# Expert weights applied to the result rows of each tile instead of in the last sum: a 1-core mixture-of-experts layer

## The edit

Each scattered row carries one more number, the hyperbolic tangent tanh((b-a)/2), written by ScalarE in column 258 of `x1` (`lean`). In the tile loop VectorE makes from it the weight of each row (three more instructions in `place`), and ScalarE multiplies the result rows with it while it copies them from PSUM. The load of tile j waits for these instructions too. The last stage adds two whole groups without weights. The weights' own computation ahead of the tile loop goes, and ScalarE's loop is unrolled by four instead of two.

```diff
@@ dispatch in stage B (GpSimd)
                 def scatter(i):
                     pool.wait_ge(rt, RT * (i + 1))
+                    pool.wait_ge(leaned, i + 1)
@@ stage B, ScalarE
+                def lean(i):
+                    act.wait_ge(rt, RT * i + 5)
+                    A(x1[:].rearrange("p b t c -> p (b t) c")[:, :, LEAN], lead[:], ACT.Tanh, scale=0.5).then_inc(leaned, 1)
...
                         A(hid[:, c, :], X[c % 2][:], ACT.Gelu, bias=b1[:, c:c + 1]).then_inc(gelu_ok, 1)
+                        if has_prev and b == 0 and c == 1:
+                            lean(i - 1)
@@ stage B, VectorE, choose
-                    V.tensor_copy(top2[:, at].rearrange("p (t k) -> p t k", k=TOPK), mx8[:, :, 0:TOPK]).then_inc(rt, 1)
+                    need(dve, leaned, i)
+                    V.tensor_tensor(lead[:], mx8[:, :, 1], mx8[:, :, 0], ALU.subtract).then_inc(rt, 1)
@@ stage C, SyncE, load(j, q)
                     hold(sp, x_turned, j - XB + 1)
-                    hold(sp, dest_ok, j - XB + 1)
+                    hold(sp, shared, 3 * (j - XB + 1))
@@ stage C, ScalarE, before the tiles
-                act.wait_ge(pads_ok, 2)
-                A(ev[:], ev[:], ACT.Exp).then_inc(exps, 1)
@@ stage C, ScalarE, keep_y
+                    act.wait_ge(shared, 3 * (j + 1))
-                    A(yb[:, u], ps_y[u][:, 0:D], ACT.Copy).then_inc(y_kept, 1)
+                    A(yb[:, u], ps_y[u][:, 0:D], ACT.Copy, scale=share[:, q:q + 1]).then_inc(y_kept, 1)
@@ stage C, VectorE, before the tiles
-                V.tensor_tensor(ev[:], t2[:, :, 1], t2[:, :, 0], ALU.subtract).then_inc(pads_ok, 1)
-                dve.wait_ge(exps, 1)
-                then(V.tensor_scalar(den[:], ev[:], 1.0, None, ALU.add))
-                then(V.reciprocal(den[:], den[:]))
-                then(V.tensor_copy(wts[:, :, 0], den[:]))
-                then(V.tensor_tensor(wts[:, :, 1], ev[:], den[:], ALU.mult))
@@ stage C, VectorE, place(j, q)
                     V.scalar_tensor_tensor(dest[:, q:q + 1], xb[:, q, SECOND:SECOND + 1], ex[:, bass.ds(j, 1)],
                                            xb[:, q, TOK2:TOK2 + 1], ALU.is_equal, ALU.add).then_inc(dest_ok, 1)
+                    V.tensor_scalar(even[:, q:q + 1], xb[:, q, LEAN:LEAN + 1], -0.5, 0.5, ALU.mult, ALU.add).then_inc(shared, 1)
+                    V.scalar_tensor_tensor(share[:, q:q + 1], xb[:, q, SECOND:SECOND + 1], ex[:, bass.ds(j, 1)],
+                                           xb[:, q, LEAN:LEAN + 1], ALU.is_equal, ALU.mult).then_inc(shared, 1)
+                    dve.wait_ge(shared, 3 * j + 2)
+                    V.tensor_tensor(share[:, q:q + 1], share[:, q:q + 1], even[:, q:q + 1], ALU.add).then_inc(shared, 1)
@@ stage C, VectorE, combine(g)
                     for k in range(TOPK):
                         if k:
-                            dve.wait_ge(fin, c + G4)
-                        for j in range(G4):
-                            at = (g * G4 + j) * TOPK + k
-                            V.scalar_tensor_tensor(gx(g)[:, j], gy(g)[:, j, k * D:(k + 1) * D], wt[:, at:at + 1],
-                                                   gx(g)[:, j], ALU.mult, ALU.add).then_inc(fin, 1)
+                            dve.wait_ge(fin, c + 1)
+                        V.tensor_tensor(gx(g), gx(g), gy(g)[:, :, k * D:(k + 1) * D], ALU.add).then_inc(fin, 1)
+                    dve.wait_ge(fin, c + 2)
```

More of the change, by code:

```diff
@@ L412 @@
 ROW = D + 8
-TOK2, SECOND = D, D + 1
+TOK2, SECOND, LEAN = D, D + 1, D + 2
 def dispatch(pool, t, x1, slot_u, done):
@@ L478, in delta_and_gate @@
         rl = sb("rl", [P, PT, NEXP]); mx8 = sb("mx8", [P, PT, 8]); mi8 = sb("mi8", [P, PT, 8], U32)
-        ef = sb("ef", [P, PT * TOPK]); oh = sb("oh", [P, PT * TOPK, NEXP])
+        ef = sb("ef", [P, PT * TOPK]); lead = sb("lead", [P, PT]); oh = sb("oh", [P, PT * TOPK, NEXP])
         m_bf = sb("m_bf", [P, PT, NEXP], BF16); m_sum = sb("m_sum", [P, NEXP])
@@ L519, in delta_and_gate @@
         x1_turned, x1_kept, rt_mm = sem("x1_turned"), sem("x1_kept"), sem("router_mm")
-        rt, ranked, carried = sem("route_dve"), sem("ranked"), sem("carried")
+        rt, ranked, carried, leaned = sem("route_dve"), sem("ranked"), sem("carried"), sem("leaned")
         w1_high = sem("w1_high")
@@ L531, in delta_and_gate @@
         tails = (TR, B3)
-        top2, m_acc = keep["top2"], keep["m_acc"]
+        m_acc = keep["m_acc"]
         def hp(h):
@@ L1294, in recur, with gate @@
                             keep_x1(i - 1, 1)
-                def gate(i, b):
+                def lean(i):
+                    act.wait_ge(rt, RT * i + 5)
+                    A(x1[:].rearrange("p b t c -> p (b t) c")[:, :, LEAN], lead[:], ACT.Tanh, scale=0.5).then_inc(leaned, 1)
+                def gate(i, b, has_prev):
                     half = 2 * i + b
@@ L1389, in step @@
                     for b in range(2):
-                        gate(i, b)
+                        gate(i, b, has_prev)
                     if has_next:
@@ L1404, in _ @@
                 keep_routes(PAIRS - 1)
+                lean(PAIRS - 1)
             @block.vector
@@ L1789, in choose @@
                     c = RT * i
-                    at = bass.ds(i * (PT * TOPK), PT * TOPK)
                     dve.wait_ge(rt_turned, i + 1)
@@ L1909, in experts_and_combine @@
         pad = sb("pad", [P, NEXP]); pad_i = sb("pad_i", [P, NEXP], I32)
-        ev = sb("ev", [P, TILES]); wts = sb("wts", [P, TILES, TOPK]); den = sb("den", [P, TILES])
+        share = sb("share", [P, 4]); even = sb("even", [P, 4])
         XB = 4
-        xb = sb("xb", [P, XB, ROW]); dest = sb("dest", [P, 4], U32); xt = parts("xt", [P, 2, CH, P]); sg = sb("sg", [P, 2, D]); av = sb("av", [P, 2, D])
+        xb = sb("xb", [P, XB, ROW]); dest = sb("dest", [P, 4], U32); shared = sem("shared"); xt = parts("xt", [P, 2, CH, P]); sg = sb("sg", [P, 2, D]); av = sb("av", [P, 2, D])
         avt = parts("avt", [P, 2, CH, P]); yb = sb("yb", [P, 2, D])
@@ L1939, in experts_and_combine @@
         zero_ok, normed, rest = sem("zero_ok"), sem("normed"), sem("last_rows")
-        exps, zeroed, spare_ok = sem("gate_exp"), sem("pads_zeroed"), sem("spare_zeroed")
+        zeroed, spare_ok = sem("pads_zeroed"), sem("spare_zeroed")
         x_in = [sem(f"x_in{i}") for i in range(XB)]; w_high, w_low, x_low, a_low = sem("w_high"), sem("w_low"), sem("x_low"), sem("a_low")
@@ L1947, in experts_and_combine @@
         out_ok = sem("out")
-        FIN = 4 * G4
+        FIN = 2 + 2 * G4
         xs = t["xs_d"]
@@ L1982, in load_y @@
                     if g >= YB:
-                        sp.wait_ge(fin, FIN * (g - YB) + 2 * G4)
+                        sp.wait_ge(fin, FIN * (g - YB) + 2)
                     sp.dma_start(gy(g), ytok[:, g * G4:(g + 1) * G4, :]).then_inc(gy_in[g % YB], 16)
@@ L2115, in silu, with keep_y @@
                     A(sg[:, u], ps_g[u][:, 0:D], ACT.Silu).then_inc(silu_ok, 1)
-                def keep_y(j, u):
+                def keep_y(j, u, q):
                     act.wait_ge(y_mm, j + 1)
@@ L2120, in keep_y, with step @@
                         act.wait_ge(y_out[u], 8 * (j - u))
-                    A(yb[:, u], ps_y[u][:, 0:D], ACT.Copy).then_inc(y_kept, 1)
-                def step(j, u):
+                    act.wait_ge(shared, 3 * (j + 1))
+                    A(yb[:, u], ps_y[u][:, 0:D], ACT.Copy, scale=share[:, q:q + 1]).then_inc(y_kept, 1)
+                def step(j, q):
+                    u = q % 2
                     if not isinstance(j, int) or j + 1 < NMOE:
@@ L2129, in step @@
                     if not isinstance(j, int) or j > 1:
-                        keep_y(j - 2, u)
+                        keep_y(j - 2, u, (q + 2) % 4)
                 keep_x(0, 0)
@@ L2134, in _ @@
                 for j in range(1, 4):
-                    step(j, j % 2)
+                    step(j, j % 4)
                 act.wait_ge(w_low, WP)
@@ L2138, in _ @@
                     act.dma_start(gx(g), tok("x1_d")[:, g * G4:(g + 1) * G4, :]).then_inc(front_in, 16)
[L2139 to L2145, removed]
+                    step(2 * g + 4, 2 * g % 4)
+                    step(2 * g + 5, (2 * g + 1) % 4)
+                with act.Fori(FRONT // 2 + 1, NMOE // 4 - 1) as i:
+                    for q in range(4):
+                        step(4 * i + q, q)
+                for j in range(NMOE - 4, NMOE):
+                    step(j, j % 4)
                 for j in (NMOE - 2, NMOE - 1):
                     keep_a(j, j % 2)
-                    keep_y(j, j % 2)
+                    keep_y(j, j % 2, j % 4)
                 def root(g):
@@ L2227, in _ @@
                 V.scalar_tensor_tensor(xrow_i[:], tb[:], float(P), xrow[:], ALU.mult, ALU.add).then_inc(tiles_ok, 1)
-                t2 = top2[:].rearrange("p (t k) -> p t k", k=TOPK)
-                V.tensor_tensor(ev[:], t2[:, :, 1], t2[:, :, 0], ALU.subtract).then_inc(pads_ok, 1)
-                dve.wait_ge(exps, 1)
```

(18 more changed lines are left out.)

## What the kernel has to compute

```python
router_logits = x_flat @ router_w + router_b
topk_weights, topk_indices = jax.lax.top_k(router_logits, k=2)
topk_weights = jax.nn.softmax(topk_weights, axis=-1)
... # rows sorted by expert
ff_gate = jax.lax.ragged_dot(sorted_tokens, we_gate, group_sizes)
ff_up = jax.lax.ragged_dot(sorted_tokens, we_up, group_sizes)
activated = jax.nn.silu(ff_gate) * ff_up
ff_out = jax.lax.ragged_dot(activated, we_down, group_sizes)
ff_out = ff_out * sorted_weights[:, None]
output_flat = jnp.zeros_like(x_flat).at[sorted_token_idx].add(ff_out)
...
x = _layernorm(x + output_flat)
```

## The kernel as it stood

| | |
|---|---|
| time, median of 3 | 2118.97 us |
| profiled execution | 2124.57 us, its span 2122.6 us, mean granted clock 0.805 |
| busy: PE, DVE, ACT, POOL | 1548.1, 1368.2, 957.8, 444.1 us |
| tile loop, 1700 to 2000 us, per 100 us | PE 92.3 to 93.1, DVE 42.4 to 42.7, ACT 46.0 to 46.3, POOL 31.1 to 31.6; granted clock 1.00 |
| 2000 to 2060 us | PE 19.8, DVE 36.3, ACT 20.7; DMA 233 GB/s, 0.64 busy |
| 2060 us to the end (63 us) | DVE 54.2, ACT 27.8; DMA 239 GB/s, 0.66 busy |

### Its profile

One profiled execution on the slowest core, in us unless ns is written; L12 is line 12 of the kernel. 1 busy time (PEld: TensorE's weight loads), 2 busy tenths in 40 slices (PEclk: granted clock), 3 DMA queues, 4 the chain that ended last, 5 costly groups with the idle time before them and its releaser, 6 DMA issues. The chain is left out here.

```text
span 2122.6 us, 40509 instructions
## 1 busy us (share of the span) xinstructions
PE 1548.1 (73%) x12217; PEld 1191.8 (56%) x12218; DVE 1368.2 (64%) x3875; ACT 957.8 (45%) x1990; POOL 444.1 (21%) x473
## 2 busy tenths in 40 slices
PE   6773339889789689688688688697327899999900
PEld 3453128577477377376477476484316677777700
DVE  7992354787777678588587588773573344444478
ACT  6761332554455355345355345523433344444434
POOL 6781100000300300300300300302042233333300
PEclk9996766968869769768769768777559999999955
DMA  5658540232332422422421421332434322222285
GB/s 193 200 189 207 121 90 2 50 81 80 106 76 62 111 70 63 116 80 55 107 80 53 114 78 53 91 90 74 152 104 136 124 85 85 87 85 86 85 310 214
DMA packets 305689, 225.36 MB, mean 106 GB/s; under 512 B 181792, under 2 KB 273952, under 8 KB 305280
## 3 DMA queue, kind: packets, MB, share of 16 engines
q1 hardware_dynamic: 242240, 160.94, 26.9%
q0 software_dynamic: 15232, 43.53, 5.7%
q10 hardware_dynamic: 48064, 18.88, 3.4%
HBM read 131.47 MB, written 91.82 MB: 105 GB/s over the span
## 5 line engine op out<-in xcount | busy, mean ns | idle before, releaser
L2011 POOL DMA_INDIRECT y_d<-C_yb,C_dest x136 | 132.1, 971 | 316.6 <-ACT C_yb L2121 312.4
L1436 DVE SCALAR_TENSOR_TENSOR B_conv<-B_ps_x,B_cw,B_conv 128x511 f32<-128x511 f32 (+2 forms) x192 | 143.4, 747 | 39.1 <-ACT B_conv L1160 34.5
L422 POOL DMA_INDIRECT xs_d<-x,slot_u x128 | 133.4, 1042 | 159.6 <-DVE m_acc L1837 122.8
L689 POOL MEMSET B_z<- 128x256 f32 (+4 forms) x40 | 5.4, 186 | 769.3 <-DMA B_z<-scr_a 769.3
L2246 DVE TENSOR_TENSOR C_xt_low<-C_ps_x,C_xt_high 128x256 fp32r<-128x256 f32 x136 | 57.8, 425 | 146.6 <-ACT C_xt_high L2105 146.6
L2240 DVE TENSOR_TENSOR C_av<-C_sg,C_ps_g 128x256 f32<-128x256 f32 x136 | 57.3, 421 | 114.1 <-ACT C_sg L2115 113.2
L2045 PE MATMUL C_ps_g<-C_w_high,C_xt_high 128*128 x272 | 121.9, 448 | 0.3 <-issue 0.3
L2115 ACT ACTIVATE C_sg<-C_ps_g 128x256 f32<-128x256 f32 x136 | 52.3, 385 | 129.9 <-PE C_ps_g L2045 123.1
L2045 PE MATMUL C_ps_g<-C_w_high,C_xt_low 128*128 x272 | 109.3, 402 | 0.0
L2045 PE MATMUL C_ps_g<-C_w_low,C_xt_high 128*128 x272 | 109.2, 402 | 0.0
L1160 ACT ACTIVATE B_conv<-B_ps_x,B_cw 128x512 f32<-128x512 f32 x64 | 43.9, 685 | 140.7 <-PE B_ps_x L746 136.2
(11 more groups left out here) (329 smaller groups left out, 4427.5 us busy)
## 6 DMA issues: line engine op xcount, KB each, us to landing
C_xb<-xs_d SPq DMA_DIRECT2D x136, 132.0 KB
C_w_high<-y_d SPq DMA_DIRECT2D x12, 1024.0 KB, 14.2
A_band<-fir_long POOLq DMA_DIRECT2D x32, 256.0 KB, 6.3
A_work<-xT SPq DMA_DIRECT2D x16, 512.0 KB, 5.0
v_d<-A_v_tok SPq DMA_DIRECT2D x16, 512.0 KB, 3.4
short_d<-A_sh_tok SPq DMA_DIRECT2D x16, 512.0 KB, 3.2
B_xa<-xT SPq DMA_DIRECT2D x8, 1024.0 KB, 6.4
B_v_tok<-v_d SPq DMA_DIRECT2D x8, 1024.0 KB, 5.7
```

The source lines that it names most:

```text
L422: pool.indirect_dma_start(t["xs_d"][:, :], bass.IndirectOffsetOnAxis(ap=slot_u[:, c:c + 1], axis=0), x1[:, b, j, :], None).then_inc(done, 16)
L1436: V.scalar_tensor_tensor(conv[:, g % 2, k:], X[g % 2][:, :SEQ - k], cw[:, g // 4, gg % CH, 3 - k:4 - k], conv[:, g % 2, k:], ALU.mult, ALU ...
L2011: pool.indirect_dma_start(t["y_d"][:, :], bass.IndirectOffsetOnAxis(ap=dest[:, q:q + 1], axis=0), yb[:, u], None).then_inc(y_out[u], 16)
```

## Expected

A two-tile ring from TensorE's products through SiLU, product, address and load was taken to set the loop's pace with TensorE. Sum: 2119 + 26 + 2 - 12 - 2 = 2133 us; predicted 2132 us, range 2108 to 2156.

## Measured

Run time went up by 0.85%.

The kernel after took 2136.39 us (median of 19 runs, 2121.97 to 2148.52), the kernel before, run beside it, 2118.68 us (2098.04 to 2127.86): a ratio of 1.0085, 95% interval 1.0062 to 1.0108, or 13 to 23 us slower. The forecast was 2132 us.

A forecast was written before the change was run, and what follows sets the result against it.

The forecast's parts named there:

- The two small terms of the sum, +2 and -2 us: Tanh and its wait for eight pairs, +2 us; low parts of the expert weights starting 2 us earlier, -2 us.
- Main cause: Tile loop: the load waits for three more VectorE instructions, 0.4 us more, half per tile: 0.2 us x 130 = +26 us.
- The idle time: Tile loop: TensorE idle 41.0 us in 96 tiles, 0.43 us each, before transposes, until the block's load had landed.
- Last stage: -12 us forecast: Weighted additions of about 53 us give way to 32 plain ones, 41 us with waits; VectorE sets the pace: -12.
- Stage B, +2 us forecast: The Tanh and its wait cost about 0.3 us for each of eight pairs, +2 us.
- The strongest way to slower: Tanh and Gelu share no table: seven pairs pay two 1.28 us loads each, up to +18 us, time 2151 us.
- Head of stage C, -2 us forecast: Before the tile loop: without the weights' computation, low parts of the expert weights start 2 us earlier, -2 us.
- Longer copy on ScalarE: Tile loop: the scale in the PSUM copy is ScalarE time off the path; no term in the sum.

## Afterwards

### Why the prediction was right, and which of its steps missed

The time came out 17.7 us above before, where 13 us were forecast: a loop longer by 31.3 us, a last stage shorter by 12.6. The two small terms of the sum, +2 and -2 us, were both not to be seen in the runs; that they cancelled is luck.

**Main cause: the load's wait grew by 0.39 us in a ring of two tiles. Right, and sized rightly.** The load of tile j may start only when VectorE has read the gathered block of tile j-4, and in every second tile TensorE stands waiting for such a load. A late transpose of tile j delays TensorE's next products, these delay SiLU, VectorE's product and the address instruction behind it, and this one releases the load of tile j+2; so the ring closes every two tiles. The change put three one-element instructions into that wait: from the start of the address instruction to the release it took 0.21 us before and 0.60 us after. The forecast took 0.4 us, half per tile, 26 us in all. With the same three instructions executed but taken out of the wait the tile loop took 448.5 us, with them in it 476.1 us: 27.6 us for 136 tiles, 0.20 us each. With only the last of the three taken out of the wait (0.20 us) it took 462.0 us. Against the kernel before the loop grew by 31.3 us (444.8 to 476.1); the 3.5 us that are left (444.8 to 448.3 with no weights in the loop at all) were not explained. About 2 of them are in the steady loop, 3.10 us per tile instead of 3.09; ScalarE's loop unrolled by four, a shift of other transfers or the spread between executions may stand behind them, and none of these was tested alone.

**The idle time was misread, though the sum did not use it.** The forecast read 41.0 us in 96 waits as 0.43 us of idle time in each of 96 tiles, of 3.06 us each (3.09 by the starts of the address instruction). The row counts the matmul queue and the weight-load queue of TensorE both. The matmul queue alone waited 47 times for 15.5 us before, that is 0.33 us in every second tile, and 0.68 us after. The increase per two tiles, 0.35 us, is near the 0.39 us by which the ring grew and the 0.42 us by which two tiles did (2 x 0.21).

**Last stage: -12 us forecast, -12.6 measured.** 128 weighted additions of 256 elements became 32 plain ones of 1024, which took 1.22 us each, as estimated from a 1088-element one of 1.29 us. A group of 512 rows needed 2.48 instead of 3.38 us of additions, 0.90 us less, but one group followed the other 0.77 us sooner (5.15 to 4.38 us), as the statistics no longer began ahead of the end of the additions: 12.3 us for 16 groups. The forecast had noted that the stage would move more bytes per us; that cost nothing here. Once data arrived, the DMA engines moved as much in both kernels (393 GB/s and a busy share of 1.05 to 1.07 over 40 us), and VectorE worked 19.5 us or more of every 20 us there.

**Stage B, +2 us forecast: not to be seen.** The Tanh lasted 0.21 us and, between two Gelu instructions, ran without a table load:

```profile
1014.18 0.69 ACT L1310 ACTIVATE B_hid<-B_ps_x,B_b 128x512 f32<-128x512 f32 x1 [1.37 <-PE B_ps_x L998]
1014.77 0.21 ACT L1300 ACTIVATE x<-B_lead 128x8 f32<-128x8 f32 x1
1016.47 0.69 ACT L1310 ACTIVATE B_hid<-B_ps_x,B_b 128x512 f32<-128x512 f32 x1 [1.50 <-PE B_ps_x L998]
```

ScalarE waited 1.50 us for TensorE right behind it, so it lay in a pause. With the weights left out of the loop the kernel was 7 to 16 us faster than before, while loop and last stage account for 8.9 us; so stage B costs a few us at most, and a loss of 2 us could not be told from none. The strongest way to slower, two table loads of 1.28 us around each Tanh, did not come about: the group of Gelu's table loads counts 8 in both kernels, and the only load for the added Tanh is that of the last pair, in a pause before its wait for VectorE.

```profile
L1310 ACT ACT_TABLE_LOAD x8 | 10.3, 1283 | 5.5 <-PE B_ps_x L998 5.3
...
L1300 ACT ACT_TABLE_LOAD x1 | 1.3, 1283 | 0.0
```

**Head of stage C, -2 us forecast: wrong.** VectorE did start the low parts of the expert weights 2.1 us earlier (14.2 us after its large memset instead of 16.3: 1542.79 to 1556.99, before 1548.84 to 1565.13). But the first transpose came 30.5 us after that memset in both kernels (1573.3 - 1542.8 and 1579.3 - 1548.8). GpSimd's last scatters of rows are behind it. The loads of the first blocks wait for them too, and were issued at 1571.18 us, when the last scatter had been issued by 1568.99; from the start of the last scatter to the first transpose it took 6.3 us before (1573.0 to 1579.3) and 6.2 us after (1567.1 to 1573.3). The step took an earlier start on one engine for an earlier end of several.

```profile
1567.09 1.90 POOL L422 DMA_INDIRECT xs_d<-x,slot_u  x1 [0.30 <-issue]
...
1571.18 3.64 SPq L1983 DMA_DIRECT2D C_xb<-xs_d  x4
...
1573.32 0.66 PE L2042 MATMUL C_ps_x<-C_ident,C_xb 128*128 128x128 f32 x2 [31.12 <-DMA C_xb<-xs_d]
```

**Longer copy on ScalarE: off the path, as said.** The copy from PSUM went from 384 to 475 ns with a scale for each row, and ScalarE waited 41 us for the weight in 300 us of loop. With both kept and the load released by the address instruction alone, the loop took 448.5 us, against 448.3 with neither. The Trainium skill, "ScalarE: Activation LUTs", section "What ACT_TABLE_LOAD costs", gives about 93 ns for each per-partition pointer operand; the trace's 91 ns agree.

### What to carry to other kernels

Where an engine's small instruction releases a buffer whose next load is late, its length counts in full, divided by the number of tiles that the ring spans; the same work behind the release cost nothing here. So put the reads of the buffer first, release it there, and let the load wait for the last reader only, not for what is computed from it: releasing one instruction earlier gave back 14.1 us of the 27.6. Before counting a gain at the start of a stage, look at every engine that the first instruction waits for.

### What the runs showed of the hardware

- Four one-element VectorE instructions in a row took 0.60 us together: independent ones started 0.06 to 0.13 us apart, the one that waited for its predecessor 0.25 us after it.
- Gelu and Tanh ran one behind the other on ScalarE with no table load between them, while Sqrt, Exp, Silu and Gelu each had loads of 1.28 us.
- The part ahead of the tile loop took 1573.3 to 1587.0 us in four profiled executions of the same instructions, the three longer ones in a set of runs where the kernel before was 11.5 us longer too. So profiles must be compared by stage: the spans of the kernels before and after differed by 12.7 us, where loop and last stage together differed by 18.7.
